# Attention in a two-attention block with experts: scores from unpadded rows of 17, weighted means alternating between column groups

## The diff under test

The array `keys` and the ScalarE copies that fill it are gone, with their semaphore. The scores take weights and moving data straight from the 17 rows of each head in `qk` and `qm`. The weighted means go in two parts of four heads in place of three of four, two and two; within a part each product is followed by one in the other column group. In the halves with attention 1 as the light part, all of the second part now stands between the two rounds of bf16 products. `eT` of the expert stage, which lay in `keys`, gets an array of its own.

```diff
@@ buffers
-        keys = two("keys", [128, 4, 2, N])
+        eT = two("eT", [128, CAP])
...
@@ TensorE, scores(p, a, n, s, half)
                 if s == 0:
-                    pe.wait_ge(keys_ready[p], c2(n, a))
                     pe.wait_ge(qm_ready[p], c2(n, a))
                 else:
                     pe.wait_ge(exp_done[p], c8(n, a, 0, half))
                 for g in range(2):
                     for j in (2 * half, 2 * half + 1):
-                        ins = pe.matmul(bank(p, j, HALF, g * N, (g + 1) * N), keys[p][:, j, g, s * HALF:(s + 1) * HALF],
-                                        qm[p][:, g, :], start=True, stop=True)
+                        r = 32 * j
+                        ins = pe.matmul(bank(p, j, HALF, g * N, (g + 1) * N),
+                                        qk[p][r:r + HD + 1, 2 + g, s * HALF:(s + 1) * HALF],
+                                        qm[p][r:r + HD + 1, g, :], start=True, stop=True)
                 ins.then_inc(st_ps[p], 1)
@@ TensorE, weighted(p, a, n, part)
-                heads = ((0, 4, 1, 5), (2, 6), (3, 7))[part]
-                if part < 2:
-                    pe.wait_ge(exp_done[p], c8(n, a, 1, part))
-                for h in heads:
-                    j, g = h % 4, h // 4
+                pe.wait_ge(exp_done[p], c8(n, a, 1, part))
+                for g in range(2):
                     for s in range(2):
-                        ins = pe.matmul(ps[32 * j:32 * j + 32, 4 * p, g * N:(g + 1) * N], va[p][:, s, h, :],
-                                        pT[p][:, s, 2 * j + g, :], start=(s == 0), stop=(s == 1))
-                if part == 2:
+                        for j in (2 * part, 2 * part + 1):
+                            ins = pe.matmul(ps[32 * j:32 * j + 32, 4 * p, g * N:(g + 1) * N], va[p][:, s, 4 * g + j, :],
+                                            pT[p][:, s, 2 * j + g, :], start=(s == 0), stop=(s == 1))
+                if part == 1:
                     ins.then_inc(o_ps[p], 1)
@@ TensorE, half(light, heavy), light part of attention 1
                     for s in range(2):
                         for i in range(2):
                             max_scores(lp, 1, lnum, s, i)
-                        if heavy:
-                            weighted(hp, ha, hn, 1 + s)
+                        if heavy and s == 0:
+                            weighted(hp, ha, hn, 1)
                         if heavy and ha == 0 and not first(hn) and s == 0:
                             turn_rows(hp, hn - 1)
@@ light part of attention 0
                         weighted(hp, ha, hn, 1)
-                        weighted(hp, ha, hn, 2)
@@ ScalarE
-            def spread_keys(p, a, n):
-                for j in range(4):
-                    ins = act.activation(keys[p][32 * j:32 * j + 32, j, :, :], qk[p][32 * j:32 * j + 32, 2:4, :], ACT.Identity)
-                ins.then_inc(keys_ready[p], 1)
...
-                    act.wait_ge(qk_copied[lp], lnum * 2 + 2)
-                    spread_keys(lp, 1, lnum)
...
-                elif more:
-                    act.wait_ge(qk_roped[lp], c1(lnum))
-                    spread_keys(lp, 0, lnum)
```

More of the change, by code:

```diff
@@ L180, in program @@
         eu = two("eu", [128, MAIN + 1], U32)
-        eT = [k[:, :, :, :].rearrange("p j g n -> p (j g n)")[:, 0:CAP] for k in keys]
         ey = [r[:, :, :].rearrange("p g n -> p (g n)")[:, 0:(MAIN + 1) * H].rearrange("p (c h) -> p c h", h=H) for r in rt]
@@ L238, in program @@
         qkb_ready = sems("qkb_ready")
-        keys_ready = sems("keys_ready")
         v_ready0 = sems("v_ready0")
@@ L1030, in _ @@
                 dve.memset(bank(p, 0, 128, 2 * N, 32 * BLOCKS), 1.0)
-                dve.memset(keys[p][:, :, :, :], 0.0)
                 dve.memset(mx[p][:, :, :], 0.0)
```

## The computation

```python
def layernorm(x, eps=1e-5): ...                       # over the 128 channels
h = concat(tok(x), txt)                                # 64 images, 36 + 128 = 164 tokens, 128 channels
# attention 0: 8 heads of 16 channels, rotary positions
z = layernorm(h)
q, k, v = split_heads(z @ Wqkv.T + bqkv)               # (b, 8, 164, 16) each
q, k = rope(q), rope(k)
p = softmax(einsum('bhqd,bhkd->bhqk', q, k) * 16**-0.5)
h = h + einsum('bhqk,bhkd->bhqd', p, v) @ Wproj.T + bproj
# the ffn block on y = layernorm(h): attention 1, then a mixture of experts
x1 = layernorm(y) * ln1_g + ln1_b
q, k, v = heads(x1 @ wq), heads(x1 @ wk), heads(x1 @ wv)
p = softmax(einsum('bqhd,bkhd->bhqk', q, k) * 16**-0.5)
y = y + einsum('bhqk,bkhd->bqhd', p, v) @ wo
x2 = layernorm(y) * ln2_g + ln2_b
gates, experts = top2(softmax(x2 @ wr))                # 64 experts
out = h + y + sum_k gate_k * (gelu(x2 @ w1[e_k] + b1) @ w2[e_k] + b2)   # limited slots per expert
```

## Where the time went without the edit

| | |
|---|---|
| median of three runs | 3503.36 us |
| span of the profiled execution | 3503.5 us |
| TensorE (PE) busy | 2801.6 us, 80% |
| its weight loads (PEld) busy | 2362.8 us, 67% |
| VectorE (DVE) busy | 1731.9 us, 49% |
| GpSimd (POOL) busy | 1536.8 us, 44% |
| ScalarE (ACT) busy | 1010.9 us, 29% |
| granted TensorE clock, 600 to 1100 us | 0.87 |
| start of four halves in a row, and of the next | 1005.38, 1023.82, 1043.37, 1058.59, 1073.65 us |

### One profiled run, no edit

How to read it: one execution, slowest core, us unless ns; L and a number is a source line. 1 busy time by engine, 2 the same in 40 slices (tenths; PEclk the granted TensorE clock), 3 DMA queues, 4 the chain that set the end, 5 groups by cost and what they waited for, 6 DMA issues and landing times.

```text
span 3503.5 us, 57716 instructions
## 1 busy us (share of the span) xinstructions
PE 2801.6 (80%) x19616; PEld 2362.8 (67%) x19616; DVE 1731.9 (49%) x5227; ACT 1010.9 (29%) x1887; POOL 1536.8 (44%) x1759
## 2 busy tenths in 40 slices
PE   4498899999999999999999999987999999980000
PEld 3377777777777777777777777766888888870000
DVE  3456666666666666666666666652212221212222
ACT  0033333333333333333333333332222222220000
POOL 1325555555455545555554545553454444450000
PEclk8689989889889888988988898888999999995555
DMA  6900000000000000000000000002232323211111
GB/s 173 205 7 13 17 10 11 11 12 10 11 14 9 10 9 11 8 8 12 7 8 8 11 7 8 12 6 77 81 92 78 90 82 96 86 57 46 47 47 45
DMA packets 160707, 135.88 MB, mean 39 GB/s; under 512 B 44950, under 2 KB 131668, under 8 KB 160680
## 3 DMA queue, kind: packets, MB, share of 16 engines
q1 hardware_dynamic: 66504, 80.23, 7.9%
q10 hardware_dynamic: 52672, 43.16, 4.7%
q0 software_dynamic: 41504, 12.13, 1.9%
HBM read 85.58 MB, written 71.29 MB: 45 GB/s over the span
## 4 chain that ended last, share of the span: by engine, by line
PE 45%; DVE 15%; issue 14%; DMA 13%; POOL 7%; ACT 3%; SPq 1%; DVEq 1%; POOLq 0%; ACTq 0%
PE ps L613 16%; PE ps L552 11%; DMA out<-big 8%; POOL choice_y L1016 5%; PE ps L562 5%; DMA choice_y<-rt,eu 3%; PE ps L622 3%; PE ps L592 3%; DVE rt L1216 3%; PE ps L565 2%; DVE qkb L1224 2%; PE ps L539 1%; DVE qm L1269 1%; ACT qkb L825 1%; PE ps L601 1%
## 5 line engine op out<-in xcount | busy, mean ns | idle before, releaser
L552 PE MATMUL ps<-qm,keys 128*82 128x164 f32 x4096 | 733.7, 333 | 81.1 <-DVE qm L1269 81.1
L552 PEld LDWEIGHTS ps<-qm,keys 128*82 128x82 f32 x4096 | 630.0, 169 | 116.1 <-issue 102.4
L784 ACT ACTIVATE big<-ps 82x656 f32<-82x656 f32 x512 | 363.2, 709 | 827.0 <-PE ps L552 826.9
L613 PE MATMUL ps<-big,va 82*32 82x164 f32 x4096 | 571.4, 326 | 0.0
L1016 POOL DMA_INDIRECT choice_y<-rt,eu x384 | 365.8, 953 | 404.5 <-DVE rt L1322 302.9
L1128 DVE TENSOR_REDUCE mx<-ps 82x4 f32<-82x656 f32 x512 | 411.8, 835 | 217.2 <-PE ps L592 210.7
L613 PEld LDWEIGHTS ps<-big,va 82*32 82x32 f32 x4096 | 374.5, 116 | 121.5 <-issue 6.7
L970 POOL DMA_INDIRECT slots_x<-x,scu x256 | 367.1, 1434 | 111.3 <-issue 111.3
L871 ACT ACTIVATE big<-ps,b1c 128x656 f32<-128x656 f32 x256 | 206.6, 807 | 557.1 <-PE ps L736 557.1
L747 PE MATMUL ps<-w2s,big 128*128 128x128 f32 (+1 forms) x3072 | 365.2, 277 | 1.5 <-DVE rt L1322 1.5
L747 PEld LDWEIGHTS ps<-w2s,big 128*128 128x128 f32 (+1 forms) x3072 | 335.1, 176 | 15.9 <-issue 1.7
(11 more groups left out here) (142 smaller groups left out, 3583.0 us busy)
## 6 DMA issues: line engine op xcount, KB each, us to landing
slots_x<-zeros ACTq DMA_DIRECT2D x4, 5289.0 KB, 55.2
ex<-slots_x SPq DMA_DIRECT2D x64, 322.5 KB
w1s<-in_w SPq DMA_DIRECT2D x64, 256.0 KB
w2s<-in_w SPq DMA_DIRECT2D x64, 256.0 KB, 2.6
choice_y<-zeros ACTq DMA_DIRECT2D x32, 328.0 KB
big<-choice_y ACTq DMA_DIRECT2D x32, 328.0 KB
store<-in_x SPq DMA_DIRECT2D x64, 108.0 KB
choice_y<-rt,eu POOLq DMA_INDIRECT x384
```

The lines of the kernel that those rows point to most:

```text
L552: ins = pe.matmul(bank(p, j, HALF, g * N, (g + 1) * N), keys[p][:, j, g, s * HALF:(s + 1) * HALF], qm[p][:, g, :], start=True, stop=True)
L613: ins = pe.matmul(ps[32 * j:32 * j + 32, 4 * p, g * N:(g + 1) * N], va[p][:, s, h, :], pT[p][:, s, 2 * j + g, :], start=(s == 0), stop=(s ...
L784: act.activation(pT[p][:, s, 4 * half:4 * half + 4, :].rearrange("p (b g) n -> p b (g n)", b=2), R[p][0:HALF, 2 * half:2 * half + 2, 0:2 * ...
```

## A guess before measuring

TensorE ends most attention waits, but a serial chain of product, VectorE or ScalarE, product bounds a half. Near 7 us saved per period, 225 us over 32, less 60 for the clock, gives 3,335 us from 3,503, range 3,230 to 3,450.

## Measured

The kernel now needs 6.4% more time.

The changed kernel takes 3732.72 us (median of four runs, 3726.76 to 3735.44) against 3503.34 (median of four runs of the kernel before): a ratio of 1.0641, 95% interval 1.0621 to 1.0661. It is slower by 6.4%, some 229 us, where 3,335 us had been forecast.

The account below looks back on a forecast made before the run.

Parts of the forecast that it names:

- the term for the clock: Attention loop: more idle time lengthens the stretches at 0.58 after attention 1 halves; 60 us taken off the saving.
- Savings of 225 us: Attention halves: shorter scores and means on the serial chain save near 7 us a period, over 32 periods.
- Half of the score products: Scores between projections and rotation, or behind the first output product: they fill a wait and give nothing.
- Its other side: Both attention 1 halves: less busy TensorE held at half clock, 14 us added per period, some 3,720 us; slower overall: 0.09.
- Sizes of the products: TensorE in attention: 16 score passes 1.4 us, from 2.39; alternating column groups, 16 passes some 1.2 us, 32 in 2.4.
- What the sum had for the means: Per half: means save 0.7 us in attention 0; in attention 1, first means 0.6, the rest about 1.1.
- The ScalarE copies that filled the padded keys: Ahead of the scores: copies end before the masked queries are there, so their removal alone gives nothing.

## Afterwards

### Why the prediction was wrong

**The main cause.** The kernel became slower because the scores, once they work on 17 of the array's 128 rows, no longer keep TensorE's clock at 2.4 GHz. The mean granted clock in the attention loop, from 600 to 1600 us, fell from 0.87 to 0.62. The change of the scores alone took 4052.2 us against 3509.1 for the kernel before on the same chip, at a clock of 0.58. The change of the means alone took 3358.1 us at 0.88. That rows count, and not how long TensorE works, is shown by one pair: the same extra products at the same places in the changed kernel gave 3542.7 us and a clock of 0.79 on 128 rows, 3849.1 us and 0.60 on 17 rows, where TensorE was busy for 87% and 93% of the time. That the scores had merely become too short is ruled out as well: issued twice, still on 17 rows and with the old means, they left the clock at 0.60 with TensorE busy for 94% of the time, and the kernel took 4292.1 us. Zero padding that computes nothing had been holding the clock up.

**How it costs time.** Scores and means took 339.5 us less of TensorE's time, but all its other products together some 378 more, at the lower clock: the projections and the output products alone, which the change doesn't touch, went from 349.0 to 561.6 us. And TensorE was idle for 191 us more, as its shorter scores and means are only in part on the serial chain of a half: its idle time ahead of the bf16 products grew from 104.7 to 217.3 us, with the scores alone to 219.4, and ahead of the turning of the maxima from 1.9 to 83.6, with the means alone to 83.7.

**What the trace of before could have told.** The prediction read that the clock stood at 0.58 for 11.55 us after a half's idle time, and took idle time for the cause of its low stretches. It did not ask what TensorE had worked on when the clock rose again: in the kernel before that was scores on 128 rows and an output product, some 10 us after the fall. In the changed kernel the long low stretch lasts 17 us, with TensorE busy in 16.55 of 17.00, and ends just behind the 128-row projections. The Trainium skill, page "TensorE: Matmul & The Clock Gate", section "What's actually happening", says the clock is set by how busy the engine has been lately. If that is read as the busy time of the profile, this case disagrees: TensorE 94% busy with 17-row scores in its work stood at 0.60, 87% busy with padded ones at 0.88.

**The step that failed** is the term for the clock. Savings of 225 us were summed from rows at the clock of the kernel before, and 60 us were taken off because more idle time would lengthen its low stretches. A gain of 168 us was forecast and 229 us were lost: with the rest of the sum as it stood, the term would have had to be some 454 us (225 + 229) in place of 60. The cause it was given, idle time, was not the main one either: the change of the scores alone, 543 us slower at a clock of 0.58 with TensorE busy for 89% of the time, puts the loss on the scores' few rows. Half of the score products had been passed over, as filling a wait and giving nothing; in the clock they count too.

**Its other side had the right size by luck.** A TensorE held at half clock through the whole of both halves of attention 1, with 14 us added to a period there and 7 saved, for some 3,720 us, was given as the strongest way to be wrong, and 3,733 came out; all chances of slower together were put at 0.09. But the reason named, a less busy TensorE, isn't it, and the time went elsewhere: in one period the halves of attention 1 took 20.3 and 19.9 us where they had taken 18.4 and 19.6, and most of the loss was in those of attention 0, 18.05 and 16.33 us where they had taken 15.1 and 15.2. In none of the four was the clock low throughout (0.58 and 0.59 in the mean in those of attention 1, 0.69 and 0.71 in the others).

**Sizes of the products.** 16 score passes were put at 1.4 us and take 0.81 at 2.4 GHz, over four row groups; eight over two row groups take 0.79, in the changed kernel with 128-row products added. The Trainium skill, page "TensorE: Matmul & The Clock Gate", section "Measured speedup vs the span model", has a speedup of 3.07 for four row tiles, measured there with 32 rows and 512 columns; here 2.39 over 0.81 is 2.95, so the trace agrees nearly. 32 passes of the means were put at 2.4 us and take 1.90 at 2.4 GHz with the means alone; 16 were put at 1.2 and take 1.31. What the sum had for the means, 0.7 us in a half of attention 0 and 0.6 + 1.1 in one of attention 1, comes to 4.8 us of a period, 154 us in 32, and alone they gave 151: that part held.

**The ScalarE copies that filled the padded keys** were held to be off the chain, so that removing them gives nothing. No run here takes them away by themselves, but the traces bear it out: before, all 81.1 us that TensorE was idle ahead of the scores ended with the masked queries of VectorE, and its waits for ScalarE's bf16 queries and keys are 51.6 us with the copies and 51.6 without.

**The parts don't add.** Scores alone lose 543 us, means alone gain 151, both together lose 229 and not 392. On top of the 17-row scores the new means gave 319 us. At 1.2 GHz 16 passes of the means in the old order take 3.50 us and in the new one 2.40, which saves 1.10; at 2.4 GHz they take 1.89 and 1.31, which saves 0.58. The clock is a little higher with them, too, 0.62 against 0.58.

**What stays open.** Whether it is rows, or cells of the array, or the switching in them, that the clock follows was not separated: the runs had 17 rows with 82 or 128 columns, against 128 rows. The new means work on 82 rows and 32 columns and kept the clock, but beside scores on 128 rows. What share idle time has in bringing the clock down isn't separated either. And 128-row products in the waits brought it back only to 0.79, with 3542.7 us, still slower than before.

### What to carry to other kernels

Where the granted clock in a stage moves between its two levels, look up what TensorE works on in the stretches before it rises, and on how many rows. Packing small products into row groups can make a set of them three times as fast and still lose, when it takes away the wide products that keep the clock up; and the loss is then found in lines that nobody changed. Try the parts of such a change one by one: here the change of the means alone, without that of the scores, makes the kernel 4.3% faster than before.

### What the runs showed of the hardware

- TensorE busy in 16.55 of 17.00 us, the clock at 0.50, with scores on 17 rows among the work; and, with these scores issued twice, 94% busy in the loop at a mean of 0.60. With scores on 128 rows and the new means a half stood at 0.93 with TensorE 78% busy.
- Adding 1,400 passes on 128 rows, which took 283.2 us of TensorE's time, made the changed kernel 190 us faster; the same on 17 rows made it 116 us slower.
- Passes over four row groups overlap: 16 on 17 rows in 0.81 us against 2.39 on 128 rows, at 2.4 GHz. At 1.2 GHz 16 take 1.42 us.
- Passes that alternate between column groups: 16 in 1.31 us over two groups, 32 in 1.90 us over four, at 2.4 GHz. In groups of eight to one column group, 32 took 3.06.
